# An earlier projection in stage two, and another order of VectorE's lifts and folds, in a two-layer graph kernel

## The chip, the cores and the metric

One core of a Trainium2 chip runs the whole program. The metric is the device time in microseconds, the median of three runs. Before the change it is 809.05 us (808.74 to 811.07). The profile shows one execution of its own.

## What is computed

`x` is 4096 x 128, `adj` is 4096 x 4096 with positive entries at about one place in a thousand and on the diagonal. Everything is fp32.

```python
def layer0(x, evals, evecs, t):               # evecs is adj
    x_spec = einsum('nk,nc->kc', evecs, x)
    coefs = exp(-evals * clip(t[0], 1e-08))[:, None]
    return einsum('nk,kc->nc', evecs, coefs * x_spec)

def layer1(x, adj, W, a):
    Wh = x @ W
    e = leaky_relu((Wh @ a[:128])[:, None] + (Wh @ a[128:])[None, :], 0.2)
    e = where((adj > 0) | eye(N), e, -9e15)
    return softmax(e, axis=1) @ Wh

x = layernorm(x + layer0(x, evals, adj, t))
x = layernorm(x + layer1(x, adj, W, a))
```

## The kernel before

The program has three stages, each written out by hand for five instruction streams (TensorE, VectorE, ScalarE, GpSimd and SP, which issues loads and stores) that meet at semaphores. There is no scheduler: the order of the calls is the order on each engine.

**Stage one** (0 to about 187 us) streams `adj` in and forms the spectrum.

**Stage two** (about 187 to 523 us) goes through `adj` again in eight groups `g` of 512 rows, each in 32 steps `k`. A step turns a 512 x 128 block on TensorE (`L729`), ScalarE copies it out of PSUM (`L957`), and TensorE multiplies the block of three steps before it into the group's sum (`back_product`, `L620`). In the last group no block is split, so VectorE has no step work. From the copied block ScalarE (`L923`, even steps) and GpSimd (`L504`, odd steps) write the int8 mask, which SP stores to DRAM (`write_mask`). While group `g` runs, group `g - 1` is finished in given steps:

- `copy_sum` and `turn_sum` bring the sum to rows; VectorE's `finish_back` adds `x` and takes the statistics; GpSimd's `invert` makes 1/std; ScalarE's `centre` and `scale_rows` make the normalised rows, released as `x1_ready`.
- `turn_rows` (`L640`), `copy_x1T`, `project_src` (`L651`), `keep_src`, `project_values` (`L661`), `keep_values`: the rows times the weights. `keep_values` releases `values_ready`.
- VectorE's `keep_dst` takes four small tables from the same PSUM bank and releases `dst_ready` for the group's four tiles.

**Stage three** attends. Its scores are laid out as 32 tiles `t` of 128 source nodes by four column chunks `c` of 1024 destinations. One tile goes through:

- a *lift*, 128 x 1024. VectorE does it in one operation (`lift`, `L1141`), or ScalarE's `bend` and GpSimd's `lift` (`L527`) do it for the tiles in `POOL_TILES` (27, 29 and 31 in chunk 0);
- `add_mask(c, j)`, a DMA with addition that GpSimd issues (`L534`) for the tile pair `j` = tiles 2j and 2j+1. It waits for both lifts;
- `exponent` on ScalarE (`L929`), and `attend` on TensorE (`L760`, two matmuls, four rows of the profile), about 1.72 us per tile.

The lifts need a *shift* for each column, from the smallest score under the mask. It comes from *folds*: VectorE's `take_nearest` (`L1193`, 128 x 1024) folds one tile's int8 mask bytes and its `minus_dst` into `nearest`. A task `(c, j)` is the two folds of a tile pair in chunk `c`. SP loads the task's mask bytes (*pens*, 256 KB, `load_pens`, `L403`) into one of eight places, once the task that used the place before has been folded. From group seven's tasks to the end of the first part the places go 0, 1, 4, 7 in turn; 4 and 7 lie in `turned_pens`, 0 and 1 in `pens`. After the last fold of a chunk TensorE turns `nearest` (`turn_nearest`, `L701`), VectorE takes the minimum (`find_least`, `L1147`), TensorE spreads it (`spread_least`, `L710`), and VectorE makes the shift (`make_shift`, `L1155`, `L1159`) and keeps it for GpSimd (`keep_shift`, `L1176`). GpSimd's lifts wait for `keep_shift`.

Chunk 0's tiles 0 to 23 are lifted with a first shift, from the 24 tiles folded by then; the others with the true one. `join_sums` (`L1262`) puts the two parts together when TensorE has ended chunk 0, and the tasks of `LATE_TASKS` can be folded only after it.

The tables that set the order here: `BACK_TASKS[g]` and `FOLD_STEPS[g]`, which task's folds stand in which step of group `g`; `FIRST_TASKS`, folded behind stage two in the code that begins with `lifts(12, 13)`; `LIFT_STEPS`, the steps of the last group at which VectorE lifts tiles 0 to 11. A tile's lift must not come before the turns of its slot of `work` are done: tiles 8 to 11 wait for step 23 and tiles 12 to 15 for step 31 of the last group. `load_pens` in stage two is called in SP's loop over the quarters of a group, behind `write_mask` in the last group.

## Time and profile before

| | us |
|---|---|
| median of three runs | 809.05 |
| lowest, highest | 808.74, 811.07 |
| the profiled execution, whole | 808.1 |
| its span, first to last instruction | 806.4 |
| mean granted TensorE clock | 0.985 of full |
| TensorE matmul busy | 759.5 (94%) |
| VectorE busy | 645.3 (80%) |
| ScalarE busy | 601.2 (75%) |
| GpSimd busy | 413.7 (51%) |

Of the profile, times are microseconds from the start of the span. PE is TensorE, DVE VectorE, ACT ScalarE, POOL GpSimd, and SPq the queue of SP. A row of a timeline merges equal instructions that follow each other; in brackets stands the idle time of the engine before it and what ended it. A DMA share near 1 means that all 16 DMA engines had packets in work throughout.

### The profile page before, as it was taken

The page shows a single profiled execution, that of the slowest core. Times are in us where ns is not written, and L with a number is a line of the kernel's source. Part 1 is how long each engine was busy: PE and PEld are TensorE (multiplying, and loading weights), DVE is VectorE, ACT ScalarE, POOL GpSimd, SP SyncE. Part 2 cuts the span into 40 slices and gives each one's busy share as a digit, 9 for nine tenths or more (in the row PEclk, how much of TensorE's full clock was granted, in tenths as well). Part 3 has the DMA queues.
Part 4 walks back from the last instruction along what each step waited for, and adds up shares of the span by engine and source line. Part 5 has one row for each costly group of instructions (what it writes and reads, how often), then busy time and mean ns, then how long its engine had stood idle before and what let it go on. Part 6 is the DMA issues. An engine that isn't in the chain of part 4 may idle for free.

```text
span 806.4 us, 10842 instructions
## 1 busy us (share of the span) xinstructions
PE 759.5 (94%) x3366; PEld 522.4 (65%) x3366; DVE 645.3 (80%) x887; ACT 601.2 (75%) x886; POOL 413.7 (51%) x296
## 2 busy tenths in 40 slices
PE   8999999999999999999999999999988698989994
PEld 6788888888888888778886565545433253444441
DVE  5999999998765776779899979689868988989703
ACT  6788888887877878667776667859876777887572
POOL 1000000004676776667776758821975779679901
PEclk9999999999999999999999999999999989999998
DMA  9999999997889998879979885995999999999993
GB/s 340 416 416 416 416 416 417 416 411 279 270 290 294 297 316 267 288 278 315 346 255 349 273 291 159 286 269 142 271 301 302 275 296 300 294 288 286 286 286 92
DMA packets 100516, 246.05 MB, mean 305 GB/s; under 512 B 5842, under 2 KB 59252, under 8 KB 84212
## 3 DMA queue, kind: packets, MB, share of 16 engines
q1 hardware_dynamic: 90912, 178.28, 61.5%
q0 software_dynamic: 9216, 67.11, 30.5%
q8 instruction: 22, 0.36, 0.2%
q14 instruction: 26, 0.21, 0.1%
q10 hardware_dynamic: 340, 0.08, 0.0%
HBM read 174.15 MB, written 20.97 MB: 242 GB/s over the span
## 4 chain that ended last, share of the span: by engine, by line
PE 50%; DMA 13%; issue 13%; POOL 11%; DVE 8%; ACT 2%; SPq 1%; DVEq 0%; POOLq 0%; ACTq 0%
PE ps L581 21%; PE ps L626 12%; PE ps L729 9%; DMA mask_dram<-mask 4%; PE ps L620 4%; DMA turned_pens<-mask_dram 4%; POOL late_rows L527 4%; DMA late_rows<-mask_dram 4%; POOL mask L504 3%; DVE nearest L1193 2%; POOL work L527 2%; PE ps L760 2%; DVE ps L1200 1%; DMA work<-mask_dram 1%; POOL work L534 1%
## 5 line engine op out<-in xcount | busy, mean ns | idle before, releaser
L504 POOL TENSOR_SCALAR mask<-adjT_high 128x512 int8<-128x512 f32 x104 | 170.4, 1639 | 261.2 <-ACT adjT_high L957 250.4
L1036 DVE TENSOR_TENSOR adjT_low<-ps,adjT_high 128x512 fp32r<-128x512 f32 x200 | 133.8, 685 | 56.5 <-ACT adjT_high L957 55.8
L1036 DVE TENSOR_TENSOR split_low<-work,split_high 128x1024 fp32r<-128x1024 f32 (+1 forms) x129 | 156.3, 1217 | 16.2 <-ACT split_high L839 4.5
L729 PEld LDWEIGHTS ps<-ident,work 128*128 128x128 f32 x1024 | 127.2, 141 | 50.0 <-issue 26.7
L839 ACT ACTIVATE split_high<-work 128x1024 fp32r<-128x1024 f32 x127 | 134.3, 1061 | 32.8 <-PE ps L581 25.4
L957 ACT ACTIVATE adjT_high<-ps 128x512 fp32r<-128x512 f32 x200 | 117.3, 599 | 49.4 <-PE ps L729 45.4
L729 PE MATMUL ps<-ident,work 128*128 128x128 f32 x1024 | 153.5, 273 | 0.0
L760 PE MATMUL ps<-work,values 128*128 128x512 f32 x256 | 114.2, 596 | 8.9 <-ACT work L929 8.9
L760 PE MATMUL ps<-late_rows,values 128*128 128x512 f32 x256 | 115.9, 609 | 3.2 <-ACT late_rows L929 3.2
L581 PE MATMUL ps<-split_high,adjT_high 128*128 128x512 f32 x256 | 101.4, 396 | 2.6 <-DVE split_low L1036 2.6
L626 PE MATMUL ps<-adjT_high,split_high 128*128 128x512 f32 x200 | 95.5, 478 | 6.6 <-DVE adjT_low L1036 6.3
L581 PE MATMUL ps<-split_high,adjT_low 128*128 128x512 f32 x256 | 100.8, 394 | 0.0
L581 PE MATMUL ps<-split_low,adjT_high 128*128 128x512 f32 x256 | 100.8, 394 | 0.0
L760 PEld LDWEIGHTS ps<-late_rows,values 128*128 128x128 f32 x256 | 49.2, 196 | 65.3 <-issue 55.7
L760 PEld LDWEIGHTS ps<-work,values 128*128 128x128 f32 x256 | 47.0, 190 | 67.2 <-issue 50.5
L929 ACT ACTIVATE work<-work,bias_dst 128x1024 f32<-128x1024 f32 x64 | 70.6, 1143 | 23.0 <-DMA work<-mask_dram 23.0
L929 ACT ACTIVATE late_rows<-late_rows,bias_dst 128x1024 f32<-128x1024 f32 x64 | 70.5, 1137 | 19.3 <-DMA late_rows<-mask_dram 19.3
L626 PE MATMUL ps<-adjT_low,split_high 128*128 128x512 f32 x200 | 79.1, 395 | 0.0
L626 PE MATMUL ps<-adjT_high,split_low 128*128 128x512 f32 x200 | 78.2, 391 | 0.0
L527 POOL TENSOR_TENSOR late_rows<-base_rows,late_rows 128x1024 f32<-128x1024 f32 x25 | 71.4, 2939 | 0.1
L527 POOL TENSOR_TENSOR work<-base_rows,work 128x1024 f32<-128x1024 f32 x22 | 64.3, 3104 | 7.5 <-DVE base_rows L1176 7.5
L923 ACT ACTIVATE mask<-adjT_high 128x512 int8<-128x512 f32 x96 | 60.1, 626 | 9.6 <-DMA mask_dram<-mask 9.5
(116 smaller groups left out, 1169.0 us busy)
## 6 DMA issues: line engine op xcount, KB each, us to landing
work<-in_adj SPq DMA_DIRECT2D x32, 2048.0 KB, 9.7
work<-in_adj SPq DMA_DIRECT2D x63, 1024.0 KB, 12.0
work<-mask_dram POOLq DMA_DIRECT2D x32, 1024.0 KB, 11.0
late_rows<-mask_dram POOLq DMA_DIRECT2D x32, 1024.0 KB, 8.6
mask_dram<-mask SPq DMA_DIRECT2D x64, 256.0 KB, 8.6
turned_pens<-mask_dram SPq DMA_DIRECT2D x34, 256.0 KB, 4.4
pens<-mask_dram SPq DMA_DIRECT2D x30, 256.0 KB, 4.8
x_rows<-in_x SPq DMA_DIRECT2D x32, 64.0 KB, 9.0
```

The lines of the kernel that those rows point to most:

```text
L504: nc.gpsimd.tensor_scalar(mask[:, batch % MASKS, first:first + GW], turned_part(g, k), 0.0, None, ALU.is_le).then_inc(masks_pool, 1)
L527: nc.gpsimd.tensor_tensor(halves(score_tile(t)), base_rows[:, c % 2, :, :], halves(score_tile(t)), ALU.subtract).then_inc(lifted_pool, 1)
L581: mm = nc.tensor.matmul(ps[:, 2 * q + b, :], xs[:, s, :], adjs[:, cols], start=(first and s == 0 and n == 0), stop=(last and s == SLOTS - ...
L620: nc.tensor.matmul(ps[:, 4 + g % 2, :], filtered[:, m, :], adjT_whole[:, m % 4, :], start=(m == 0), stop=(m == TILES - 1)).then_inc(adjT_u ...
L626: mm = nc.tensor.matmul(ps[:, 4 + g % 2, :], ys[:, m, :], adjs, start=(m == 0 and n == 0), stop=(m == TILES - 1 and n == 2))
L729: mm = nc.tensor.transpose(ps[:, k % 4, u * P:(u + 1) * P], work[:, s, c:c + P], ident[:, :])
L760: mm = nc.tensor.matmul(ps[:, bank + b, :], values[:, t, :], score_tile(t)[:, b * GW:(b + 1) * GW], start=(t in starts), stop=(t in stops))
L839: nc.scalar.activation(piece_parts(q)[0], work[:, s, q * PIECE:(q + 1) * PIECE], ACT.Copy)\
L923: nc.scalar.activation(mask[:, batch % MASKS, first:first + GW], turned_part(g, k), ACT.Relu, bias=1.0, scale=-1.0 / TINY).then_inc(masks_ ...
L929: nc.scalar.activation(score_tile(t), score_tile(t), ACT.Exp, bias=bias_dst[:, t:t + 1], scale=-SCALE)\
L957: nc.scalar.activation(part[:, k % 4, :], ps[:, k % 4, :], ACT.Copy)\
L1036: return nc.vector.tensor_tensor(low, whole, high.bitcast(fp32), ALU.subtract)
```

## The change

Three things are changed, and no operation is added or left out.

- In the last group (`g` = 7) the rows of group 6, the seventh, are finished sooner: `invert` in step 9 instead of 11, `centre` 10 instead of 11, `scale_rows` 12 instead of 13, `turn_rows` 14 instead of 16, `copy_x1T` 15 instead of 17, `project_src` 16 instead of 19, `keep_src` 17 instead of 20, `project_values` 18 instead of 23, `keep_values` 19 instead of 25, `keep_dst` 20 instead of 26.
- The tasks (1,12) and (1,13) go from `FIRST_TASKS` into the last group, and the folds there and the lifts of tiles 8 to 11 get other steps.
- Behind stage two VectorE does lifts 14 to 19, `keep_dst` and the folds of (0,14) and (0,15) first, then what chunk 0's shift needs, and the folds of (1,14) and (1,15) only after that shift. TensorE's second `turn_nearest` and `spread_least` stand two tiles later.

```diff
-        7: chunk_tasks(1, (10, 11)) + chunk_tasks(0, (12, 13)),
+        7: chunk_tasks(1, (10, 11)) + chunk_tasks(0, (12, 13)) + chunk_tasks(1, (12, 13)),
     }
-    FIRST_TASKS = chunk_tasks(1, (12, 13)) + chunk_tasks(0, (14, 15)) + chunk_tasks(1, (14, 15))
+    FIRST_TASKS = chunk_tasks(0, (14, 15)) + chunk_tasks(1, (14, 15))
...
-        7: (6, 7, 8, 11, 27, 28, 29, 30),
+        7: (6, 8, 10, 11, 20, 21, 22, 23, 26, 27, 29, 30),
...
# TensorE, project(g, k)
+                soon = g == GROUPS - 2
-                if k == 16:
+                if k == (14 if soon else 16):
                     turn_rows(g)
-                if k == 19:
+                if k == (16 if soon else 19):
                     project_src(g)
-                if k == 23:
+                if k == (18 if soon else 23):
                     project_values(g)
...
# TensorE, chunk 0
-                        if t == 14:
+                        if t == 16:
                             pe.wait_ge(shift_made, 2)
                             turn_nearest(1, 2)
-                        if t == 16:
+                        if t == 18:
                             spread_least(2)
...
-            LIFT_STEPS = (9, 10, 12, 13, 15, 16, 18, 19, 21, 22, 24, 25)
+            LIFT_STEPS = (9, 10, 12, 13, 15, 16, 18, 19, 24, 25, 26, 27)
...
-                    if k == 26 and g > 0:
+                    if k == (20 if g == GROUPS - 1 else 26) and g > 0:
                         keep_dst(g - 1)
...
# VectorE, behind stage two
-            lifts(14, 15)
+            lifts(14, 15, 16, 17, 18, 19)
+            keep_dst(GROUPS - 1)
             take_both(n)
-            lifts(16, 17)
             take_both(n + 1)
-            keep_dst(GROUPS - 1)
-            take_both(n + 2)
-            take_both(n + 3)
-            lifts(18, 19)
+            lifts(20, 21)
             for b in range(2):
                 find_least(1, b)
-            take_both(n + 4)
-            take_both(n + 5)
-            n += len(FIRST_TASKS)
+            lifts(22, 23)
...
             make_shift(0, 1)
-            lifts(20, 21)
+            lifts(24, 25)
+            take_both(n + 2)
+            take_both(n + 3)
+            n += len(FIRST_TASKS)
+            keep_shift(0)
+            lifts(26, 28)
             for b in range(2):
                 find_least(2, b)
-            lifts(22, 23)
-            keep_shift(0)
             nc.vector.tensor_tensor(first_shift, first_shift, shift, ALU.subtract).then_inc(shift_change, 1)
-            lifts(24, 25, 26, 28, 30)
+            lifts(30)
```

What this makes of the engines' rows, at three places. Line numbers of the changed kernel are one or two higher.

VectorE in the last group, from the lifts on, before (`work<-slope_src` is a lift, `nearest<-` a fold, `minus_dst<-ps` the first operation of `keep_dst`, `x_rows<-ps` the start of the last `finish_back`):

```order
L1141 SCALAR_TENSOR_TENSOR work<-slope_src,slope_dst,turned 128x1024 x10
L1124 TENSOR_SCALAR minus_dst<-ps 128x4
L1125 TENSOR_SCALAR steep_dst<-ps 128x4
L1126 TENSOR_SCALAR slope_dst<-ps 128x4
L1127 TENSOR_SCALAR bias_dst<-ps 128x4
L1193 SCALAR_TENSOR_TENSOR nearest<-turned_pens,minus_dst,nearest 128x1024 x4
L1141 SCALAR_TENSOR_TENSOR work<-slope_src,slope_dst,turned 128x1024 x2
L1113 TENSOR_TENSOR x_rows<-ps,x_rows 128x512
```

and now:

```order
L1143 SCALAR_TENSOR_TENSOR work<-slope_src,slope_dst,turned 128x1024 x6
L1126 TENSOR_SCALAR minus_dst<-ps 128x4
L1127 TENSOR_SCALAR steep_dst<-ps 128x4
L1128 TENSOR_SCALAR slope_dst<-ps 128x4
L1129 TENSOR_SCALAR bias_dst<-ps 128x4
L1195 SCALAR_TENSOR_TENSOR nearest<-turned_pens,minus_dst,nearest 128x1024 x4
L1143 SCALAR_TENSOR_TENSOR work<-slope_src,slope_dst,turned 128x1024 x3
L1195 SCALAR_TENSOR_TENSOR nearest<-pens,minus_dst,nearest 128x1024
L1143 SCALAR_TENSOR_TENSOR work<-slope_src,slope_dst,turned 128x1024
L1195 SCALAR_TENSOR_TENSOR nearest<-pens,minus_dst,nearest 128x1024 x3
L1143 SCALAR_TENSOR_TENSOR work<-slope_src,slope_dst,turned 128x1024 x2
L1115 TENSOR_TENSOR x_rows<-ps,x_rows 128x512
```

`keep_dst` and the folds of (0,12) and (0,13) now stand before lifts 8 to 11, and the four folds of (1,12) and (1,13) are new here.

VectorE behind stage two, from the last `keep_dst` to the true shift of chunk 0, before (`late_rows<-slope_src` is a lift, `least<-ps` the minimum, `base_rows<-ps` and `ps<-ps` the shift):

```order
L1127 TENSOR_SCALAR bias_dst<-ps 128x4
L1193 SCALAR_TENSOR_TENSOR nearest<-turned_pens,minus_dst,nearest 128x1024 x4
L1141 SCALAR_TENSOR_TENSOR late_rows<-slope_src,slope_dst,turned 128x1024 x2
L1147 TENSOR_REDUCE least<-ps 128x4 x2
L1193 SCALAR_TENSOR_TENSOR nearest<-pens,minus_dst,nearest 128x1024 x4
L1155 SCALAR_TENSOR_TENSOR base_rows<-ps,slope_src 128x512 x2
L1159 SCALAR_TENSOR_TENSOR ps<-ps,base_rows 128x512 x2
```

and now, up to `keep_shift`:

```order
L1129 TENSOR_SCALAR bias_dst<-ps 128x4
L1195 SCALAR_TENSOR_TENSOR nearest<-turned_pens,minus_dst,nearest 128x1024 x4
L1143 SCALAR_TENSOR_TENSOR late_rows<-slope_src,slope_dst,turned 128x1024 x2
L1149 TENSOR_REDUCE least<-ps 128x4 x2
L1143 SCALAR_TENSOR_TENSOR late_rows<-slope_src,slope_dst,turned 128x1024 x2
L1157 SCALAR_TENSOR_TENSOR base_rows<-ps,slope_src 128x512 x2
L1161 SCALAR_TENSOR_TENSOR ps<-ps,base_rows 128x512 x2
L1143 SCALAR_TENSOR_TENSOR late_rows<-slope_src,slope_dst,ps 128x1024 x2
L1195 SCALAR_TENSOR_TENSOR nearest<-pens,minus_dst,nearest 128x1024 x4
L1178 TENSOR_TENSOR base_rows<-ps,slope_src 128x1024
```

The four folds of (1,14) and (1,15) have gone from before the shift to between it and `keep_shift`. Both lists begin with `keep_dst`; four lifts that stood behind folds before it and after it now stand ahead of it.

SP's queue around the last mask writes (`mask_dram<-mask`), before:

```order
L388 DMA mask_dram<-mask 128x4x512 x4
L403 DMA turned_pens<-mask_dram 128x2048 x2
L449 DMA x_dram<-x_rows 128x4x128
L403 DMA pens<-mask_dram 128x2048 x2
L441 DMA x_rows<-x_dram 128x4x128
```

and now:

```order
L388 DMA mask_dram<-mask 128x4x512 x2
L403 DMA turned_pens<-mask_dram 128x2048
L388 DMA mask_dram<-mask 128x4x512 x2
L403 DMA turned_pens<-mask_dram 128x2048
L403 DMA pens<-mask_dram 128x2048 x2
L449 DMA x_dram<-x_rows 128x4x128
L441 DMA x_rows<-x_dram 128x4x128
```

The load of (0,14) has gone ahead of the last two mask stores, that of (0,15) is now the first behind them, and those of (1,14) and (1,15) stand before the store of the last rows.

## Rows read from the trace of the kernel before

**Rows 1.** The page: TensorE's busy share; the DMA queue of the adds.

```profile
PE 759.5 (94%) x3366; PEld 522.4 (65%) x3366; DVE 645.3 (80%) x887; ACT 601.2 (75%) x886; POOL 413.7 (51%) x296
...
q0 software_dynamic: 9216, 67.11, 30.5%
```

**Rows 2.** Timeline of TensorE: start, us, engine, line, operation, xcount [idle before <-releaser].

```profile
499.09 0.60 PE L640 MATMUL ps<-ident,x_rows 128*128 128x128 f32 x4
...
540.58 1.88 PE L760 MATMUL ps<-work,values 128*128 128x512 f32 x4
545.44 1.06 PE L701 MATMUL ps<-ident,nearest 128*128 128x128 f32 x8 [2.97 <-DVE nearest L1193]
...
549.77 1.95 PE L710 MATMUL ps<-ident,least 128*128 128x128 f32 x16
...
564.52 25.92 PE L760 MATMUL ps<-late_rows,values 128*128 128x512 f32 x60
592.62 3.70 PE L760 MATMUL ps<-work,values 128*128 128x512 f32 x8 [2.19 <-ACT work L929]
...
646.86 3.78 PE L710 MATMUL ps<-ident,least 128*128 128x128 f32 x16 [4.43 <-DVE least L1147]
```

**Rows 3.** The chain that ended last, 500 to 660 us: start, us, what.

```profile
525.91 16.66 DMA turned_pens<-mask_dram
...
580.41 10.99 DMA work<-mask_dram
...
598.62 13.08 DMA turned_pens<-mask_dram
```

**Rows 4.** Timeline of VectorE.

```profile
508.81 5.22 DVE L1141 SCALAR_TENSOR_TENSOR work<-slope_src,slope_dst,turned 128x1024 f32<-128x1024 f32 x4 [5.15 <-PE ps L729]
...
514.40 5.81 DVE L1193 SCALAR_TENSOR_TENSOR nearest<-turned_pens,minus_dst,nearest 128x1024 f32<-128x1024 int8 x4
...
524.86 0.69 DVE L1113 TENSOR_TENSOR x_rows<-ps,x_rows 128x512 f32<-128x512 f32 x1 [1.55 <-PE ps L633]
...
537.99 2.70 DVE L1193 SCALAR_TENSOR_TENSOR nearest<-turned_pens,minus_dst,nearest 128x1024 f32<-128x1024 int8 x2 [0.53 <-DMA turned_pens<-mask_dram]
542.59 2.70 DVE L1193 SCALAR_TENSOR_TENSOR nearest<-turned_pens,minus_dst,nearest 128x1024 f32<-128x1024 int8 x2 [1.90 <-DMA turned_pens<-mask_dram]
...
554.24 1.41 DVE L1155 SCALAR_TENSOR_TENSOR base_rows<-ps,slope_src 128x512 f32<-128x512 f32 x2
...
590.48 0.69 DVE L1262 TENSOR_TENSOR sumT<-ps,turned 128x512 f32<-128x512 f32 x1 [9.27 <-PE ps L760]
...
611.72 2.71 DVE L1200 SCALAR_TENSOR_TENSOR ps<-turned_pens,minus_dst,ps 128x1024 f32<-128x1024 int8 x2 [2.72 <-DMA turned_pens<-mask_dram]
```

**Rows 5.** Stretches: us, busy of PE, PEld, DVE, ACT, POOL, PEclk, DMA share, GB/s.

```profile
540.00:550.00 10.00, 7.03 (x25) 3.44 (x24) 7.97 (x8) 9.22 (x10) 0.86 (x1) 1.00 0.77 224
550.00:560.00 10.00, 10.00 (x42) 5.81 (x41) 9.39 (x11) 10.00 (x11) 0.34 (x1) 1.00 0.34 92
...
600.00:610.00 10.00, 9.44 (x25) 4.13 (x25) 8.63 (x7) 8.05 (x9) 6.56 (x4) 1.00 1.06 299
...
640.00:650.00 10.00, 5.57 (x20) 3.90 (x19) 7.86 (x10) 9.39 (x16) 9.24 (x7) 0.80 1.03 282
```

**Rows 6.** Timeline of GpSimd: two mask closings and two issues of adds.

```profile
507.62 1.48 POOL L504 TENSOR_SCALAR mask<-adjT_whole 128x512 int8<-128x512 f32 x1 [1.76 <-ACT adjT_whole L957]
510.13 2.50 POOL L504 TENSOR_SCALAR mask<-adjT_whole 128x512 int8<-128x512 f32 x1 [1.03 <-DVE work L1141]
...
547.98 0.86 POOL L534 DMA_DIRECT2D late_rows<-mask_dram  x1 [12.25 <-DVE late_rows L1141]
...
568.12 0.88 POOL L534 DMA_DIRECT2D late_rows<-mask_dram  x1 [1.29 <-DVE late_rows L1141]
```

**Rows 7.** Timeline of ScalarE: the last group's rows scaled, its values kept.

```profile
529.36 1.28 ACT L879 ACTIVATE x_rows<-x_rows,rstd 128x128 f32<-128x128 f32 x4 [0.91 <-POOL rstd L495]
...
534.77 0.59 ACT L898 ACTIVATE values<-ps 128x508 f32<-128x508 f32 x1 [0.97 <-PE ps L661]
```

13 lines of the change are left out of this document (7 added, 6 removed).

## The prediction, made before the changed kernel was timed

> **What bounds the kernel now.** I read the page's busy shares first, then the chain of waits, the busy time by stretches, and the engines' timelines between 499 and 650 us. TensorE is busy 94% of the span [rows 1], so the time is what TensorE does plus what it waits. Stage two ends near 523.5 us, and from there to 590.4 us TensorE attends column chunk 0. It runs back to back there except at one place of size, 2.97 us before the turn of chunk 0's minimum at 545.44, put down to a VectorE fold [rows 2]. The chain says where that fold comes from: a load of mask bytes, issued behind the mask writes of stage two, that lands 16.66 us after 525.91 [rows 3]. It is the second of two; the folds that read them start at 537.99 and 542.59, each after an idle stretch that ends with the DMA [rows 4]. So (0,14) lands near 537.9 and (0,15) near 542.5.
>
> Behind it lie two weaker limits. The DMA shares are 0.77 and 0.34 at 540 to 560 us while GpSimd has nothing to add, and 1.06 at 600 to 610 [rows 5]. GpSimd's adds for tiles 18/19 and 24/25 leave only at 547.98 and 568.12, since VectorE's lifts come late [rows 6]. In chunk 1 VectorE is the bound. It starts at 590.48, when TensorE has ended chunk 0 (its 9.27 us of idle end with TensorE), waits 2.72 us at 611.72 for another mask load, and TensorE waits for it up to the spread at 646.86 [rows 2, 4]. Hence everything behind 590 us hangs on when TensorE ends chunk 0, and on that 2.72.
>
> **Part one: the seventh group's rows sooner.** No operation is added. On TensorE the turn of the rows goes from step 16 to 14, the projections from 19 and 23 to 16 and 18. Now that turn stands at 499.09 [rows 2]; a step is 1.30 us, so step 14's place is 496.5, and the projections' are 499.5 and 503.0. ScalarE delivers a copy some 2.25 us after a step's turn begins when a mask closing stands between: for project_src at 499.2, for project_values at 502.7, 0.3 us before each is wanted; the rows are ready at about 495.1, 1.4 us before. Cost between 0 and 0.6 us if ScalarE misses the two; I take 0, as the slack is positive at each. The values, kept in step 25 so far, are kept in step 19, which is at 506.1.
>
> **Part two: VectorE in stage two.** Now VectorE idles 5.15 us before 508.81, for the turns that free the third slot of the work buffer [rows 4]. In the new order it ends lift 7 at 503.7 as before, waits for the values until 506.1, then does keep_dst (0.3), four folds of (0,12) and (0,13) (1.43 each by the row at 514.40), lifts 8 to 11 (1.28 each by the row at 508.81) and four folds of (1,12) and (1,13): 506.1 + 0.3 + 5.7 + 5.1 + 5.7 = 522.9, then lifts 12 and 13 at 1.2 to 1.6 each: 525.3 to 526.1. The last group's statistics start at 524.86 now [rows 4], so 0.5 to 1.2 later. ScalarE's scaling of those rows, 529.36 to 530.6 [rows 7], is wanted by TensorE behind its fourth tile, at 524.7 + 4 x 1.72 = 531.5: 0.9 us are spare. I take 0.5, nothing on the path; at the other end TensorE waits 0.3. Four folds, 5.4 us by the pair at 537.99, have moved from behind stage two into idle time.
> GpSimd closes masks beside this: 1.48 us with VectorE idle (507.62), 2.50 beside lifts (510.13, after 1.03 idle) [rows 6]. The first becomes 2.50 too and eats that idle, so the mask writes and the load behind them stay in place. The Trainium skill (SBUF — State Buffer, "Who interferes with whom") says that a VectorE operation with two SBUF inputs keeps GpSimd's reads out; the trace agrees, by 1.02 us of closing.
>
> **Part three: behind stage two.** Lifts 14 to 19 come before any fold: 525.3 + 2.2 (statistics) + 6 x 1.2 = 534.7. keep_dst needs the last values (534.77 + 0.6 [rows 7]): 535.4 to 535.8. The load of (0,14) is issued within stage two, before the last mask write; (0,15) takes the place of the first at 525.3. Its landing has the bounds 537.9 (first of the two now) and 542.5 (second) [rows 4]. It is first in its queue with the same writes ahead, so I take 538. Folds: (0,14) 535.8 to 538.5, (0,15) to 541.2. TensorE ends tile 8 at 540.58 + 1.72 = 542.3 [rows 2]: the wait of 2.97 is gone.
> Then TensorE: turn 0.9 (543.2), two tiles 3.4 (546.6), spread 1.8 (548.4), six tiles (558.7). VectorE: lifts 20, 21 to 543.6, minimum to 544.8, lifts 22, 23 to 547.2, waits for the spread, shift 2.65 (from 554.24 now [rows 4]) to 551.1, lifts 24, 25 to 553.5, four folds to 559.0. The second turn waits for the last fold, 0.5 us. keep_shift 560.2, lifts 26 and 28 to 562.6, minimum to 563.8; TensorE has done turn and tiles 17, 18 at 563.6: 0.3 us of wait. Spread to 565.6, and 13 tiles of 1.73 (60 matmul rows are 15 tiles in 25.92 us [rows 2]) to 588.1. Now it is 564.52 + 25.9 = 590.4. **Gain 2.3 us.** The supply holds: the add for tiles 24/25 leaves at about 562.6, 5.5 us sooner than now, and TensorE wants the tile 2.3 sooner.
>
> **Part four: chunk 1.** GpSimd's first add of chunk 1 leaves 5.1 us sooner than 580.41, so TensorE's 2.19 us of waiting at 592.62 go [rows 2, 3], but VectorE's folds start with the end of chunk 0 and stay the bound: 2.3. The load of 598.62 takes 13.08 us [rows 3], with the adds that leave from 580.41 on ahead of it. These get 2.8 us more of a lead. The load is wanted 13.08 - 2.72 = 10.4 us after its issue, so 2.8 us less backlog just bring it in. An add takes some 3.8 us of all 16 engines (the software queue's 30.5% of 806.4 us [rows 1], over 64 adds), so one add fewer in its way is enough. Bounds of this term: 0 and 2.72; I take 2.7, as adds that left up to 568 have gone into the DMA's lull too.
> **Sum:** 2.3 + 2.7 = 5.0 us off the profiled execution's 808.1 (span 806.4): 803.1. The median of the runs is 0.95 above it: 804.0. Chunks 2 and 3 shift as a whole.
>
> **Rivals.**
> A, as above, 804.0: chance 0.5.
> B, the wait at 611.72 stays, since the DMA is full there (share 1.06) whatever went before: 809.05 - 2.3 = 806.8. For it: the share; against it: the adds' lead. Chance 0.2.
> C, the load of (0,15) lands late, since the adds for tiles 16 to 19 now leave at 532 and 534.7, the second of them instead of 547.98 [rows 6]: one add more, 3.8 us, in its way. Landed 541.8, taken 544.7, TensorE waits 2.3 us; the folds of (1,14), (1,15) push the second turn too, and chunk 0 ends at 590.4. What is left is part four, 0 to 2.7: 809.05 to 806.3, say 808. Chance 0.13. By the Trainium skill (DMA: Bandwidth & Descriptors, "Queues, rings and completion order") each DMA engine goes round between its queues packet by packet, so this load would share with every add in flight. The trace bears it out as far as it goes: 16.66 us to landing with adds in flight [rows 3].
> D, slower: the same load lands behind 543.5. From there each us is one us more than now, because lifts 20 to 23, the shift, four folds and keep_shift stand behind it in VectorE's queue, and GpSimd's lift of tile 27 with the last four adds waits for keep_shift. At 547 (one queued add more): 812.5. Against it: it is first in its queue. Chance 0.07.
> E, more than said: TensorE's granted clock is 0.80 at 640 to 650 us, after it waited [rows 5]; the spread at 646.86 took 3.78 us against 1.95 at 549.77 [rows 2]. With fewer waits before it the clock may stay at 1.0: 1.8 us on the path and about 1.2 in the tiles behind it, 801.0. Chance 0.10.
>
> **How the numbers follow.** The likeliest is A, 804.0. The range runs from a little under E to C and the edge of D: 800.8 to 808.2. About 0.3%, 2.4 us, is what a measurement of this kernel can tell from no change, so "faster" is below 806.6: A, E and half of B, 0.70. Same: the rest of B and C, 0.23. Slower: D, 0.07.
>
> **What would show it.** Right: TensorE's idle before the first turn of the minimum (545.44 now) is under 0.5 us; the add of tiles 18/19 leaves by 536; chunk 0 ends at 588 +/- 0.5; VectorE's folds near 606.5 in chunk 1 wait for no load. Wrong: TensorE waits at the projections of the last group (over 0.3 us), (0,15) lands after 540, the wait for a mask load in chunk 1 stays, or TensorE waits for exponents in tiles 24 to 31.

## The result, and the profile after

The changed kernel takes **802.6 us** (median of 20 runs, 800.23 to 805.46), the kernel before 808.17 us in 20 runs beside them (801.9 to 812.25). The ratio estimated from all these runs is 0.994, with a 95% interval of 0.9923 to 0.9957: faster, by 0.4 to 0.8%. (It is not the quotient of the two medians, which is 0.993.) The profiled execution took 802.57 us with a span of 800.8 us, against 808.1 and 806.4 before.

A difference of two spans is no measure of the change alone, since both kernels drift a little in code that is the same in both. So the document compares lengths of **stretches** with fixed events at their ends:

- *last group*: from TensorE's turn of `nearest` at the start of the last group (476.24 before, 474.18 after) to its last turn of sums in stage two.
- *A*: from there to `join_sums`, VectorE's first operation on the finished sums of chunk 0.
- *B*: from there to the spread of the next minimum, the spread at 646.86 in [rows 2].
- *C*: from there to the end of the span.

The last turn of sums stands here in TensorE's timeline before (start, us, engine, line, operation, xcount, [idle before <-releaser]):

```profile
524.16 0.66 PE L633 MATMUL ps<-ident,sumT 128*128 128x128 f32 x4 [0.69 <-ACT sumT L885]
```

TensorE's timeline after, with the rows that answer to [rows 2]:

```profile
494.44 0.60 PE L640 MATMUL ps<-ident,x_rows 128*128 128x128 f32 x4
...
522.11 0.66 PE L633 MATMUL ps<-ident,sumT 128*128 128x128 f32 x4 [0.69 <-ACT sumT L886]
522.60 7.03 PE L761 MATMUL ps<-work,values 128*128 128x512 f32 x16
530.09 0.66 PE L640 MATMUL ps<-ident,x_rows 128*128 128x128 f32 x4 [0.46 <-ACT x_rows L880]
...
540.92 1.04 PE L702 MATMUL ps<-ident,nearest 128*128 128x128 f32 x8
541.80 3.60 PE L761 MATMUL ps<-work,values 128*128 128x512 f32 x8
545.23 1.95 PE L711 MATMUL ps<-ident,least 128*128 128x128 f32 x16
...
558.28 1.06 PE L702 MATMUL ps<-ident,nearest 128*128 128x128 f32 x8 [0.80 <-DVE nearest L1195]
...
594.31 3.70 PE L761 MATMUL ps<-work,values 128*128 128x512 f32 x8 [0.17 <-ACT work L931]
...
641.10 3.78 PE L711 MATMUL ps<-ident,least 128*128 128x128 f32 x16 [6.12 <-DVE least L1149]
```

The wait of 2.97 us before the first turn of the minimum is gone. In its place stand two small ones that were not there, 0.46 at the projection rows and 0.80 before the second turn. VectorE's timeline after, for [rows 4]:

```profile
504.09 0.16 DVE L1126 TENSOR_SCALAR minus_dst<-ps 128x4 f32<-128x4 f32 x1 [3.35 <-ACT values L899]
...
516.97 4.92 DVE L1195 SCALAR_TENSOR_TENSOR nearest<-pens,minus_dst,nearest 128x1024 f32<-128x1024 int8 x3
...
524.27 0.68 DVE L1115 TENSOR_TENSOR x_rows<-ps,x_rows 128x512 f32<-128x512 f32 x1
...
534.02 0.16 DVE L1126 TENSOR_SCALAR minus_dst<-ps 128x4 f32<-128x4 f32 x1 [0.28 <-ACT values L899]
...
534.48 5.54 DVE L1195 SCALAR_TENSOR_TENSOR nearest<-turned_pens,minus_dst,nearest 128x1024 f32<-128x1024 int8 x4
...
587.31 0.69 DVE L1264 TENSOR_TENSOR sumT<-ps,turned 128x512 f32<-128x512 f32 x1 [10.13 <-PE ps L761]
...
603.13 5.55 DVE L1202 SCALAR_TENSOR_TENSOR ps<-turned_pens,minus_dst,ps 128x1024 f32<-128x1024 int8 x4
```

Four folds in a row at 534.48 and again at 603.13, with no wait for mask bytes between them: both loads for which VectorE waited at 537.99 and 542.59 in [rows 4] are in time, and so is the one of chunk 1, for which it waited 2.72 us at 611.72. The load of (0,15), in the queue of SP and in the list of issues (xcount, KB, us from issue to landing):

```profile
524.37 0.49 SPq L403 DMA_DIRECT2D turned_pens<-mask_dram  x1
```

```profile
turned_pens<-mask_dram SPq DMA_DIRECT2D x1, 256.0 KB, 8.9
```

It lands at 533.3, some 3.9 us before the fold that reads it begins (534.48 + half of 5.54). The stretches:

| stretch (us) | before | after | after - before |
|---|---|---|---|
| start of the program to the last group | 476.24 | 474.18 | -2.06 |
| last group | 47.92 | 47.93 | 0.0 |
| A, to the join | 66.32 | 65.20 | -1.12 |
| B, to chunk 1's spread | 56.38 | 53.79 | -2.59 |
| C, to the end | 159.54 | 159.70 | +0.16 |
| span | 806.4 | 800.8 | -5.6 |

So of the 5.6 us between the two profiles 2.06 stand before the first instruction that the change touches. They are drift between two executions, not the change; the twelve kernels of the experiments come to that point between 471.89 and 475.79 us. What is left is 3.55 us, -1.12 in A, -2.59 in B and +0.16 in C, and the forecast had said 5.0 (2.3 and 2.7). The medians differ by 5.6 us too, but the interval of the ratio reaches down to 0.4%, 3.5 us, and three experiments below whose A and B are those of the changed kernel (e8, e10, e12) have ratios of 0.9954, 0.9944 and 0.9957, which is 3.5 to 4.5 us. So the whole times do not speak against 3.55 us; whether the change brings more than that, no profile here shows.

### The profile page after: what moved, and what is told of

It reads as the page before. It is cut to its first block and busy times, and to the rows that moved or that the text cites. A ratio compares the mean times of both kernels' runs of the same rounds, so it can differ in the third digit from the quotient of the medians.

```text
span 800.8 us, 10842 instructions
## 1 busy us (share of the span) xinstructions
PE 755.6 (94%) x3366; PEld 519.4 (65%) x3366; DVE 644.4 (80%) x887; ACT 600.6 (75%) x886; POOL 411.4 (51%) x296
## 5 line engine op out<-in xcount | busy, mean ns | idle before, releaser
L504 POOL TENSOR_SCALAR mask<-adjT_high 128x512 int8<-128x512 f32 x104 | 167.5, 1612 | 262.1 <-ACT adjT_high L959 251.0
## 6 DMA issues: line engine op xcount, KB each, us to landing
work<-in_adj SPq DMA_DIRECT2D x63, 1024.0 KB, 12.8
```

Of the source, the lines that this page charges most:

```text
L504: nc.gpsimd.tensor_scalar(mask[:, batch % MASKS, first:first + GW], turned_part(g, k), 0.0, None, ALU.is_le).then_inc(masks_pool, 1)
```

## The experiments

All stretches and waits are from one profile each; "first turn" and "second turn" are TensorE's waits before its turns of `nearest` behind stage two, "load" VectorE's longest wait for mask bytes in B. The ratio is the time of a kernel's runs over that of runs of the kernel before on the same chip, with its 95% interval. Behind it stand 20 runs of the changed kernel, 7 to 12 of each experiment, and only 2 of e11.

| kernel | A | B | C | first turn | second turn | load | ratio |
|---|---|---|---|---|---|---|---|
| before | 66.32 | 56.38 | 159.54 | 2.97 | 0 | 2.72 | 1 |
| after | 65.20 | 53.79 | 159.70 | 0 | 0.80 | 0 | 0.994 [0.9923, 0.9957] |
| e1, rows sooner alone | 70.86 | 56.30 | 159.42 | 5.58 | 0 | 2.67 | 1.007 [1.0034, 1.0106] |
| e2, parts one and two | 63.82 | 55.23 | 159.76 | 0 | 0 | 1.59 | 0.9966 [0.9948, 0.9984] |
| e3, order alone | 72.09 | 53.77 | 160.41 | 0 | 6.46 | 0 | 1.0042 [1.0015, 1.007] |
| e4, turn two tiles sooner | 69.63 | 53.76 | 160.23 | 0 | 4.23 | 0 | 1.0028 [1.0005, 1.005] |
| e5, two copies ahead | 66.18 | 53.78 | 160.01 | 0.79 | 0.80 | 0 | 0.9975 [0.9955, 0.9994] |
| e11, eight copies ahead | 75.59 | 53.79 | 160.00 | 8.55 | 0.80 | 0 | 1.0101 [1.0038, 1.0164] |
| e6, one task later | 65.20 | 51.16 | 164.11 | 0 | 0.80 | 0 | 0.9973 [0.9943, 1.0003] |
| e7, statistics sooner | 66.35 | 53.77 | 159.99 | 0 | 0.81 | 0 | 0.9963 [0.9941, 0.9985] |
| e8, chunk 1's adds held | 65.20 | 53.78 | 160.48 | 0 | 0.80 | 0 | 0.9954 [0.993, 0.9977] |
| e10, adds of 20 to 23 held | 65.20 | 53.78 | 159.79 | 0 | 0.80 | 0 | 0.9944 [0.9907, 0.9981] |
| e12, both held | 65.19 | 53.77 | 160.19 | 0 | 0.80 | 0 | 0.9957 [0.9928, 0.9985] |
| e9, a third order | 63.82 | 53.78 | 160.59 | 0 | 0 | 0 | 0.9935 [0.991, 0.996] |

The last group took 47.91 to 47.93 us in every kernel.

### Which part of the change does it

**e1, part one alone**: the seventh group's rows sooner, the old tasks and the old order.

```diff
# before, with only this
+                soon = g == GROUPS - 2
-                if k == 16:
+                if k == (14 if soon else 16):
                     turn_rows(g)
...
-                    if k == 26 and g > 0:
+                    if k == (20 if g == GROUPS - 1 else 26) and g > 0:
                         keep_dst(g - 1)
```

> Part one alone: group 6's rows are finished and projected sooner in the last group, keep_dst stands in step 20; the folds and lifts stay where they were before the change. My theory (the sooner projection only makes room, it has no price and no gain of its own): from the turn of chunk 7's minimum to the last turn_sum of stage two 47.9 us as in both kernels, from that turn_sum to join_sums 66.3 us and from there to the spread of chunk 2's minimum 56.4 us as before; time within 0.3% of before. Rival (the projection sooner stalls TensorE on ScalarE): the last group grows by 0.3 to 0.6 us. Rival (half the gain comes from here): 2 us or more faster.

It is slower, 1.007, which neither the theory nor a rival had. The last group costs nothing, as forecast for part one, and B stays, but A grows by 4.54 us. VectorE's timeline of e1, the fold of (0,14), and TensorE's, the first turn:

```profile
537.79 2.70 DVE L1195 SCALAR_TENSOR_TENSOR nearest<-turned_pens,minus_dst,nearest 128x1024 f32<-128x1024 int8 x2 [3.38 <-DMA turned_pens<-mask_dram]
542.14 2.70 DVE L1195 SCALAR_TENSOR_TENSOR nearest<-turned_pens,minus_dst,nearest 128x1024 f32<-128x1024 int8 x2 [1.65 <-DMA turned_pens<-mask_dram]
```

```profile
544.99 1.94 PE L702 MATMUL ps<-ident,nearest 128*128 128x128 f32 x8 [5.58 <-DVE nearest L1195]
546.73 4.65 PE L761 MATMUL ps<-work,values 128*128 128x512 f32 x8
```

The fold of (0,14), which begins when its load has landed, stands 16.67 us after the last turn of sums (521.12 in e1), where before it stood 13.83 after it (537.99 - 524.16), so it is 2.84 late. Part of that lateness starts on GpSimd. Its opening of the last mask's diagonal, in the timelines of GpSimd before, in e1, and after:

```profile
523.17 1.04 POOL L515 TENSOR_SCALAR_AFFINE_SELECT mask<-mask 128x128 int8<-128x128 int8 x4
```

```profile
520.21 2.01 POOL L515 TENSOR_SCALAR_AFFINE_SELECT mask<-mask 128x128 int8<-128x128 int8 x4
```

```profile
520.26 3.00 POOL L515 TENSOR_SCALAR_AFFINE_SELECT mask<-mask 128x128 int8<-128x128 int8 x4
```

Before, VectorE is idle beside most of it (1.55 us up to 524.86 in [rows 4]). In e1 VectorE lifts for the first two thirds of it, after the change it folds and lifts all through it. VectorE is later in e1 for this reason: the projection of the values, some 0.9 us of TensorE, stood behind the turns of step 23 and now stands ahead of them. That brings these turns, for which lifts 8 to 11 wait, 0.88 us nearer to the last turn of sums (the lifts begin 14.47 us before it at 506.65, and 15.35 before it at 508.81 in [rows 4]). The mask store and the load behind it come 1.7 us later against the last turn of sums in e1 (the load issued at 523.95, 2.83 behind 521.12) than before (525.32, 1.16 behind 524.16). The other 1.2 us of the 2.84 are in the transfer (13.8 us to landing against 12.6). So in e1 sooner rows only make VectorE busy at the wrong time: the two loads behind the mask stores come late, and both stand on the path. The change escapes since it issues the load of (0,14) ahead of those stores.

The wait costs more than its length. Of the 4.54 us, 2.61 are the wait (5.58 - 2.97). TensorE's granted clock by stretches in e1 (us, busy of PE, PEld, DVE, ACT, POOL, PEclk, DMA share, GB/s):

```profile
530.00:540.00 10.00, 9.41 (x28) 4.31 (x26) 6.35 (x10) 3.61 (x5) 0.86 (x1) 1.00 1.05 298
540.00:550.00 10.00, 5.01 (x14) 3.23 (x15) 8.08 (x9) 10.00 (x11) 0.86 (x1) 0.66 0.56 172
```

The mean clock is 0.66 of full speed in the stretch with the wait, so TensorE ran there in part at the lower of its two levels, 1.2 GHz. The turn takes 1.94 us where it takes 1.06 in [rows 2], and the two tiles behind it 4.65 where they take 3.60 after the change. That is 1.9 us more.

**e2, parts one and two**: the sooner rows and the new tasks and steps in the last group, with the old order behind stage two.

```diff
# before, with part one, BACK_TASKS, FIRST_TASKS and the steps as changed, and
             lifts(14, 15)
-            take_both(n)
             lifts(16, 17)
-            take_both(n + 1)
             keep_dst(GROUPS - 1)
-            take_both(n + 2)
-            take_both(n + 3)
+            take_both(n)
+            take_both(n + 1)
             lifts(18, 19)
...
-            take_both(n + 4)
-            take_both(n + 5)
+            take_both(n + 2)
+            take_both(n + 3)
```

> Parts one and two: the tasks (1,12), (1,13) are folded within the last group, but behind stage two VectorE keeps the old order (lifts 18, 19 behind the folds, all folds before the shift) and TensorE's second turn stays behind tile 14. My theory (what counts is that the load of (0,15) is the first behind the mask writes and that four folds are gone from there): the wait before the first turn is under 0.5 us, from the last turn_sum to join_sums 65.2 us +/- 0.6 as in the changed kernel, and the wait for a mask load in chunk 1 is gone too: 3.5 us faster than before. Rival (the new order behind stage two is needed): 66 us or more up to join_sums, and the wait in chunk 1 stays: at most 1 us faster.

TensorE waits before neither turn, and A is 63.82 us: 1.38 less than with the whole change, and less than the 64.6 to 65.8 expected. B is 55.23, 1.44 more, by a wait of 1.59 us for a mask load, which was expected to be gone, in VectorE's timeline:

```profile
605.53 2.71 DVE L1202 SCALAR_TENSOR_TENSOR ps<-turned_pens,minus_dst,ps 128x1024 f32<-128x1024 int8 x2 [1.59 <-DMA turned_pens<-mask_dram]
```

A and B together are 119.05 us in e2 and 118.99 with the change. Part three, the new order behind stage two, thus moves 1.4 us from B to A and is worth nothing in sum. Parts one and two bring 3.65 of the 122.70 us that A and B took before. The two ratios, 0.9966 and 0.994, have intervals that overlap. What e2 does not separate is the four folds from the loads: moving the tasks also puts the load of (0,14) ahead of the mask stores and that of (0,15) first behind them. Of the 2.97 us that TensorE waited before, VectorE's own two waits for loads (0.53 and 1.90 in [rows 4]) make 2.43, so most of it can be laid to the loads.

**e3, part three alone**: before, with the new order; as (1,12) and (1,13) then still wait behind stage two, eight folds stand between the shift and `keep_shift`. As (0,14) and (0,15) go first in `FIRST_TASKS`, they also take the places in `pens` that come free early, and are loaded early.

```diff
# before, with the changed order behind stage two and TensorE's later turn, and
-    FIRST_TASKS = chunk_tasks(1, (12, 13)) + chunk_tasks(0, (14, 15)) + chunk_tasks(1, (14, 15))
+    FIRST_TASKS = chunk_tasks(0, (14, 15)) + chunk_tasks(1, (12, 13)) + chunk_tasks(1, (14, 15))
```

> Part three alone, with the old stage two: (1,12) and (1,13) stay behind stage two and are folded with (1,14), (1,15) between the first true shift and keep_shift. The loads of (0,14), (0,15) then use places that are free early, so no load is late. My theory: the wait before the first turn is gone, but eight folds (10.9 us) stand before the second turn instead of four, which makes TensorE wait about 6 us there; from the last turn_sum to join_sums 69.5 to 70.5 us, 3 to 4 more than before; in chunk 1 the wait for a load (2.7 us) is gone, so the whole is 0.5 to 1.5 us slower than before. Rival (the late load was all): 3 to 5 us faster than before.

TensorE's timeline shows the second turn late:

```profile
562.19 1.94 PE L701 MATMUL ps<-ident,nearest 128*128 128x128 f32 x8 [6.46 <-DVE nearest L1193]
```

A is 5.8 us longer than before (3 to 4 expected; the turn at 1.94 us shows the lower clock again), and the whole kernel 0.42% slower. The order alone, with the early loads, removes the first turn's wait and makes a longer one of the second; it needs the four folds gone that part two moves. The wait for a load in B is gone, as expected.

**e4, the turn two tiles sooner**: the changed kernel with TensorE's second turn and spread back at their old tiles.

```diff
-                        if t == 16:
+                        if t == 14:
                             pe.wait_ge(shift_made, 2)
                             turn_nearest(1, 2)
-                        if t == 18:
+                        if t == 16:
                             spread_least(2)
```

> The changed kernel, with TensorE's second turn of the minimum and its spread back behind tiles 14 and 16. My theory: TensorE comes to that turn 3.4 us sooner but must wait for the last fold of (1,15) all the same, so its wait there grows from 0.8 to about 4.2 us and chunk 0 ends 3.4 us later: 68.6 us from the last turn_sum to join_sums, and the time is 3 to 3.5 us more than the changed kernel's. Rival (slack elsewhere takes it up): under 1 us.

```profile
556.36 1.94 PE L702 MATMUL ps<-ident,nearest 128*128 128x128 f32 x8 [4.23 <-DVE nearest L1195]
```

That is TensorE's timeline: 3.43 us more of wait, as expected, and again a turn of 1.94 us, at a granted clock of 0.83 in 550 to 560. A is 4.43 longer, where 3.4 were expected: the clock takes the other 1.0. Two tiles are 3.44 us, so the later turn is there for the new order and nothing else.

### What a late load costs, rivals C and D

The forecast's rivals C and D both had the load of (0,15) land late. **e5** and **e11** make it late with two and eight copies of 256 KB from DRAM to DRAM ahead of it in its queue. They are added work that nothing reads.

```diff
+                if (c, j) == (0, 15):
+                    for i in range(AHEAD):
+                        sp.dma_start(spare_dram[i, :, :, :], mask_dram[0, 0, :, :, :]).then_inc(spare_done, 16)
```

> The changed kernel, with two spare copies of 256 KB from DRAM to DRAM put in SP's queue just ahead of the load of (0,15); nothing reads them. Two things are asked: what a late load costs in the new order, and whether TensorE's clock multiplies it. In the changed kernel the load has landed when its fold begins, 15.0 us after the last turn_sum. My theory: the copies delay its landing by 5 to 10 us, VectorE waits for it, TensorE's wait before the first turn is the delay minus about 1 us, and once that wait is beyond some 5 us the granted clock falls to half for the turn and the next tiles, 1.9 us more, as in the run of part one alone: from the last turn_sum to join_sums 70 to 77 us instead of 65.2, the whole 5 to 11 us slower than the changed kernel. Rival (the new order shields TensorE from the load): under 67 us.

> The changed kernel with eight spare copies of 256 KB, instead of two, ahead of the load of (0,15). Two copies made it land about 2 us later than the changed kernel needs it, and chunk 0 grew by 0.98 us. Theory: eight put it 8 to 12 us behind that, and TensorE's wait before the first turn becomes 6 to 10 us; from there the clock matters: TensorE is granted about half for the turn and the two tiles behind it, so that chunk 0 grows by the wait and 1.9 us: 73 to 78 us from the last turn_sum to join_sums instead of 65.2. Rival (a wait costs just its length): the growth equals the growth of the wait within 0.5 us.

VectorE's timelines, at the fold of (0,15), of e5 and of e11:

```profile
538.54 2.70 DVE L1202 SCALAR_TENSOR_TENSOR nearest<-turned_pens,minus_dst,nearest 128x1024 f32<-128x1024 int8 x2 [1.84 <-DMA turned_pens<-mask_dram]
```

```profile
548.39 2.70 DVE L1202 SCALAR_TENSOR_TENSOR nearest<-turned_pens,minus_dst,nearest 128x1024 f32<-128x1024 int8 x2 [9.60 <-DMA turned_pens<-mask_dram]
```

and TensorE's first turn in e11, and its stretches there:

```profile
551.24 1.94 PE L709 MATMUL ps<-ident,nearest 128*128 128x128 f32 x8 [8.55 <-DVE nearest L1202]
```

```profile
540.00:550.00 10.00, 2.69 (x7) 0.91 (x5) 1.48 (x2) 8.99 (x10) 0.00 (x0) 0.89 1.03 306
550.00:560.00 10.00, 8.76 (x35) 5.86 (x36) 7.75 (x8) 7.19 (x7) 1.71 (x2) 0.77 0.96 273
```

In e5 the turn waits 0.79 us and A is 0.98 longer: nearly one for one. That is far from the 70 to 77 us expected for A, though the copies did delay the landing by 5.7 us (16.9 us behind the last turn of sums against 11.2): the expectation had taken the landing to coincide with the fold, and there were 3.9 us between them. Nor does it take a wait of some 5 us for the clock to fall: e4's of 4.23 was enough. In e11 it waits 8.55 and A is 10.39 longer, the 8.55 and 1.8 by the lower clock, as in e1. VectorE's wait is 1.05 us longer than TensorE's in both (1.84 and 0.79; 9.60 and 8.55), so with the change the load may land up to 1.05 us after VectorE wants it, 5.0 us later than it did, before TensorE waits. What D says of the cost is borne out: each microsecond behind that deadline costs about one. A long wait costs some 1.8 more by the clock, which D had not counted. C and D did not happen, since the load was there in time. That adds in its way can make it late, as C has it, these copies do not test.

### Is chunk 1 VectorE's, and is there room behind it

**e6**: one fold task goes from chunk 1 to chunk 2, in the changed kernel.

```diff
-    LATE_TASKS = {1: chunk_tasks(2, range(THIRD, PAIRS)) + chunk_tasks(3, range(4)), 2: chunk_tasks(3, range(4, PAIRS))}
+    LATE_TASKS = {1: chunk_tasks(2, range(THIRD, PAIRS)) + chunk_tasks(3, range(3)), 2: chunk_tasks(3, range(3, PAIRS))}
...
-    LATE_STEPS = {1: (7, 8, 9, 11, 12, 13, 15, 16, 18, 20, 22, 24),
-                  2: (0, 2, 4, 6, 8, 10, 12, 14, 16, 18, 20, 22)}
+    LATE_STEPS = {1: (7, 8, 9, 11, 12, 13, 15, 16, 18, 20, 22),
+                  2: (0, 2, 4, 6, 8, 10, 12, 13, 14, 16, 18, 20, 22)}
```

> The changed kernel, with one task, (3,3), folded in chunk 2 instead of chunk 1. My theory (VectorE bounds chunk 1, while in chunk 2 it idles 3.2 us for TensorE's turn of the attended rows): from join_sums to the spread of chunk 2's minimum 51.1 us instead of 53.8, and the rest stays within 0.5 us of 159.7, so 2.2 to 2.7 us faster than the changed kernel. Rival (DMA or TensorE bounds chunk 1): 53.5 us or more there. Rival (chunk 2 is as full): the rest grows by 2 to 3 us, no gain.

B falls by 2.63 us, about the 2.7 of the task's two folds, so VectorE bounds chunk 1. C grows by 4.41, more than even the rival had (2 to 3). VectorE waits for five mask loads in chunk 2 (0.35 to 1.71 us), the longest of them this row of its timeline:

```profile
675.75 2.71 DVE L1202 SCALAR_TENSOR_TENSOR ps<-pens,minus_dst,ps 128x1024 f32<-128x1024 int8 x2 [1.71 <-DMA pens<-mask_dram]
```

and waits for none there after the change. TensorE has waits that it did not have (1.17, 0.52, 0.29 and 0.63 us up to 700), and a lower clock behind one that it had in both. Its rows after the change and in e6, and a stretch of e6:

```profile
668.96 10.57 PE L761 MATMUL ps<-work,values 128*128 128x512 f32 x24 [2.21 <-ACT work L931]
```

```profile
664.26 12.21 PE L761 MATMUL ps<-work,values 128*128 128x512 f32 x24 [2.21 <-ACT work L931]
```

```profile
660.00:670.00 10.00, 7.79 (x15) 3.17 (x14) 8.76 (x8) 7.68 (x9) 9.71 (x7) 0.83 1.05 300
```

The same 24 matmul rows take 1.64 us more in e6. After the change the granted clock is 1.00 from 660 to 680. So chunk 2 has no room for a task: the DMA share is 1.05 there, with the change and without it, and VectorE's loads come late.

### The 0.46 us at the projection rows

**e7**: the last group's statistics one lift sooner.

```diff
-            lifts(12, 13)
+            lifts(12)
             for _ in finish_back(GROUPS - 1):
                 pass
-            lifts(14, 15, 16, 17, 18, 19)
+            lifts(13, 14, 15, 16, 17, 18, 19)
```

> The changed kernel, with the last group's sum and statistics put between lifts 12 and 13 instead of behind 13. In the changed kernel TensorE waits 0.46 us for the last normalised rows, since VectorE came to them 1.5 us later than before the change. My theory: that wait is gone and chunk 0 is 0.3 to 0.5 us shorter (64.7 to 64.9 us from the last turn_sum to join_sums), less than the whole time can show. Rival (the wait comes from GpSimd's root or ScalarE): it stays at 0.4 or more.

The statistics start 1.24 us sooner (522.91 against 524.27, with the last turn of sums 0.12 sooner), and yet TensorE waits 1.60 us for the rows instead of 0.46 and A is 1.15 longer: the theory was wrong, and the rival right that the wait comes from GpSimd. GpSimd's timeline of e7:

```profile
526.96 0.87 POOL L534 DMA_DIRECT2D work<-mask_dram  x1 [2.96 <-DVE work L1143]
527.53 2.16 POOL L495 TENSOR_TENSOR rstd<-var,half 128x4 f32<-128x4 f32 x1
```

The scaling of the rows needs GpSimd's `rstd` (`L495`), and in GpSimd's order an add stands ahead of it that waits for lift 13. With the lift behind the statistics, the add comes late, and `rstd` with it. `rstd` starts at 526.63 after the change. To save the 0.46 us, GpSimd's order would have to change too; that was not tried.

### Why the wait in chunk 1 went

The forecast's reason was the lead of GpSimd's adds: those of chunk 1 leave 13.3 us before the join after the change (574.01), 10.07 before. **e8** takes that lead away, by holding GpSimd's lift of tile 1 of chunk 1 back until 24 tiles of chunk 0 are used.

```diff
                         if t in POOL_TILES[c]:
+                            if (c, t) == (1, 1):
+                                pool.wait_ge(probs_used, 24)
                             lift(c, t)
```

> The changed kernel, with GpSimd's first lift of chunk 1 held until TensorE has attended 24 tiles of chunk 0. This takes back the lead of GpSimd's adds and nothing else: the first add of chunk 1 leaves about 9 us before join_sums instead of 13.3 (10.1 before the change). My theory (the wait for a mask load in chunk 1 is backlog of adds): the load of the sixth task of the chunk lands 11 to 14 us after its issue instead of 7.7, VectorE waits 1.5 to 3.5 us for it near 20 us behind join_sums, and from join_sums to the spread of chunk 2's minimum it takes 55.5 to 57 us instead of 53.8; up to join_sums nothing changes (65.2). Rival (the wait went for another cause, such as the loads of (1,14), (1,15) being earlier): 53.8 us, no wait.

The first add of chunk 1 left 8.9 us before the join, nearer to it than before the change, and the wait did not come back. The load in question had landed 7.2 us after its issue, against 13.1 before and 7.7 after. **The lead of chunk 1's adds alone is not the cause.** The next suspects were the adds of tiles 20 to 23. Reckoned from the join they leave 14 us sooner with the change (542.71 and 546.30, before 559.66 and 563.47), into the DMA's lull. **e10** holds them until 31 us before the join (for 22/23 that is still 3.7 us sooner than before the change), and **e12** holds both.

```diff
# e10; e12 has this and e8's
+                    if (c, j) == (0, 10):
+                        pool.wait_ge(probs_used, 16)
                     add_mask(c, j)
```

> The changed kernel, with GpSimd's add for tiles 20/21 held until TensorE has attended 16 tiles (about 31 us before join_sums instead of 44.6; 30.8 before the change). The add for 22/23 follows it, later adds stay. The lead of chunk 1's adds alone was shown not to be the cause of the wait for a mask load in chunk 1; this asks whether those two adds are, which left in a time when the DMA was idle. New theory: with them back, the DMA is full from then on, the backlog is two adds (7.6 us) larger when the sixth load of chunk 1 is issued, and VectorE waits 1 to 3 us for it: 55 to 57 us from join_sums to the spread instead of 53.8. Rival (it is the order of the loads on SP): no wait, 53.8 us.

> The changed kernel with both holds at once: the add of tiles 20/21 waits for 16 attended tiles, and the first lift of chunk 1 on GpSimd for 24. Held alone, neither brought the wait for a mask load in chunk 1 back: the longest landing of a load into the turned places was 7.2 us with chunk 1's adds held and 9.7 us with the adds of 20 to 23 held, against 7.7 in the changed kernel, 11.9 in the run of parts one and two and 13.1 before, and a load may take 10.4. Theory (backlog is additive: it needs the late adds of 20 to 23 and the short lead together, as both kernels with the wait have them): the longest landing is 11 us or more, VectorE waits 0.5 to 3.5 us for a load, 54.5 to 57 us from join_sums to the spread. Rival (something else of the old order behind stage two, such as when SP's loads of (1,14), (1,15) and of x go): no wait, 53.8 us.

The wait came back in neither. The issues of mask loads at that place (tiles, engine, operation, xcount, KB, us to landing), after the change, in e8 and in e12:

```profile
turned_pens<-mask_dram SPq DMA_DIRECT2D x1, 256.0 KB, 7.7
```

```profile
turned_pens<-mask_dram SPq DMA_DIRECT2D x1, 256.0 KB, 7.2
```

```profile
turned_pens<-mask_dram SPq DMA_DIRECT2D x1, 256.0 KB, 9.7
```

| | before | e1 | e2 | after | e8 | e10 | e12 | e9 |
|---|---|---|---|---|---|---|---|---|
| load to landing, us | 13.1 | 13.0 | 11.9 | 7.7 | 7.2 | 9.7 | 9.7 | 6.5 |
| VectorE's wait for it, us | 2.72 | 2.67 | 1.59 | 0 | 0 | 0 | 0 | 0 |
| chunk 1's fourth add lands, us behind the join | 12.8 | 12.8 | 12.4 | 10.2 | 9.8 | 12.0 | 12.1 | 8.8 |

The load may take about 10.4 us before VectorE waits (13.08 - 2.72, [rows 3, 4]). Holding the adds of 20 to 23 costs 2.0 us of landing, so it counts when they leave, but that is 37% of the 5.4 us between before and after. The rest is not explained by what was held. Two differences between the kernels with a wait and those without were not touched: the adds of tiles 18/19, which leave 42.5 us ahead of the join before and 53.3 after, and those of 24 to 31, of which the first leaves 22.4 us ahead of it before and in e2, and 25.6 after and in e12.

The last line of the table is the landing of the last add that leaves ahead of the join. It rests on rows of GpSimd's issues such as this one before, issued at 589.17 (in e12 the add issued at 585.91 takes 12.2 us):

```profile
work<-mask_dram POOLq DMA_DIRECT2D x1, 1024.0 KB, 14.1
```

The later that add lands, the longer the load takes, and steeply at the end: 0.3 us between e12 and e2 go with 2.2 us of landing. e3 (7.9 us behind the join, the load 5.4) and e4 (4.8 and 4.1) fit the same order. So backlog of adds, which the forecast named, remains the likely cause in kind; but this is a relation between rows and no experiment, and it does not say which of the earlier adds makes the last one late.

So **the cause of the 2.59 us in B stays open**. The wait goes with the new order behind stage two (it is there in e1 and e2, and gone in e3, which has the order alone), and neither of the two groups of adds that were held, nor both, brings it back.

### A third order

**e9** keeps parts one and two. It folds (1,14) and (1,15) before chunk 0's shift, as before the change, puts `keep_shift` right behind the shift, and leaves TensorE's second turn at its old tile. Lifts 22 to 30 come behind that.

```diff
# after, behind stage two
             lifts(20, 21)
...
-            lifts(22, 23)
+            take_both(n + 2)
+            take_both(n + 3)
+            n += len(FIRST_TASKS)
...
             make_shift(0, 1)
-            lifts(24, 25)
-            take_both(n + 2)
-            take_both(n + 3)
-            n += len(FIRST_TASKS)
             keep_shift(0)
-            lifts(26, 28)
+            lifts(22, 23)
             for b in range(2):
                 find_least(2, b)
+            lifts(24, 25)
             nc.vector.tensor_tensor(first_shift, first_shift, shift, ALU.subtract).then_inc(shift_change, 1)
-            lifts(30)
+            lifts(26, 28, 30)
```

> The changed kernel with a third order behind stage two: lifts 20, 21 still go ahead of the folds of (1,14), (1,15), these stand ahead of the true shift again, keep_shift comes directly behind the shift, and TensorE's second turn and spread are back behind tiles 14 and 16. My theory (chunk 0 is as short as with the old order, 63.8 us, since no fold stands before the second turn when TensorE comes to it, and the DMA's backlog is small since the adds leave early): from the last turn_sum to join_sums 63.6 to 64.0 us, from there to the spread of chunk 2's minimum 53.8: 1.4 us less than the changed kernel. Rival (the wait for a mask load returns with any order that folds before the shift, as it did in the run of parts one and two): 55.2 us there, no gain.

TensorE's timeline of e9 has neither turn waiting:

```profile
538.62 1.04 PE L702 MATMUL ps<-ident,nearest 128*128 128x128 f32 x8
...
551.58 1.04 PE L702 MATMUL ps<-ident,nearest 128*128 128x128 f32 x8
```

A is 63.82, as in e2, and B 53.78, as after the change, both as expected: 1.39 us less than the change in A and B together, both gains at once. C is 0.89 longer in this profile. The median, 801.08 us (0.9935), is the lowest of all kernels here, but its interval, 0.991 to 0.996, covers the change's own 0.994: by whole times the two cannot be told apart.

## Why the prediction was right or wrong

The forecast was 804.0 us with a range of 800.8 to 808.2, and the median is 802.6: faster, as case A had it. The profile met the sum almost exactly (802.57 against 803.1), but partly by luck: 2.06 us of drift in unchanged code make up for a gain of the change itself that is 3.55 and not 5.0. The forecast also started from 809.05, the median of three runs; that of 20 is 808.17. The steps:

- **Part one costs nothing**: right. The last group is 47.93 us against 47.92. The turn of the rows stands 27.67 us before the last turn of sums (494.44 and 522.11), and the forecast's place, 496.5, was 27.66 before 524.16. VectorE could start `keep_dst` at 504.09, which is 506.14 in the old profile's time (2.05 later), forecast 506.1. What the step did not see is that alone it would have made the kernel slower by 4.5 us in A (e1).
- **Part two, folds in idle time**: right in kind. The four folds left the path, and e2 shows that parts one and two together carry the gain in A (63.82). The folds beside GpSimd's closings took 1.64 us each (4.92 for three) where I had taken 1.43, and the statistics started 2.16 us behind the last turn of sums against 0.70 before: 1.46 late, outside the 0.5 to 1.2. The spare 0.9 was used up and TensorE waited 0.46 us at 530.09, beyond the 0.3 of my other end, and so one of the signs that I had named for being wrong. Nor did the mask writes stay in place: the last are issued 1.26 us behind the last turn of sums (523.37), before 0.15 (524.31), since I had counted GpSimd's closings beside VectorE and not the opening of the diagonal, which took 3.00 us.
- **The load of (0,15) at 538, the first turn's wait gone**: the wait is gone, but the landing was outside my bounds of 537.9 and 542.5. It came at 533.3, in the old profile's time 535.3, 8.9 us after its issue where the first of the two loads took 12.6 before. I had reckoned with the same writes ahead of it and left the adds out; of the two adds that left just ahead of it before (524.16, two), one now leaves behind it (524.89), and the 3.7 us are about the 3.8 of one add. That it was this add is not shown. C and D failed on this; e5 and e11 show what a late landing would have cost. The adds of tiles 18/19 left at 534.04 (536.1 in the old time), forecast by 536.
- **The second turn waits 0.5 us**: it waited 0.80. A is 1.26 us longer than forecast (65.20 against 588.1 - 524.16 = 63.94): 0.67 by which the first turn came later (18.81 us behind the last turn of sums, forecast 18.14; 0.46 of it is the wait for the rows), 0.30 at the second turn, and 0.29 in small differences of the rest. **This is the term that was mis-sized: 2.3 forecast, 1.12 measured.** With the second turn not waiting, in e2 and e9, A is 1.38 shorter. Chunk 0 ended at 587.3, in the old profile's time 589.4, outside the 588 +/- 0.5 that I had named as the sign of being right.
- **Part four, the 2.72 us wait**: the size is right, 2.7 forecast and 2.59 measured in B; **the cause, "2.8 us less backlog just bring it in" by the lead of chunk 1's adds, is wrong**: e8 takes 4.4 us of lead away (13.3 to 8.9) and no wait returns. There is less backlog, 2.6 us by the fourth add's landing (12.8 to 10.2), but it comes with part three by a way that stays open, and the load landed 5.4 us sooner for it and not 2.8. So rival B fell, but not by the argument given against it. TensorE's 2.19 us of waiting at 592.62 are 0.17 now, as said.
- **Part three, the order**: I counted it as part of both gains. In the runs it takes 1.38 in A and gives 1.44 in B.
- **Rival E, the clock stays up**: it fell. The spread took 3.78 us again, behind a wait of 6.12 us instead of 4.43, and the stretches after the change show why:

```profile
625.00:640.00 15.00, 6.80 (x22) 3.03 (x20) 14.60 (x26) 10.69 (x14) 12.12 (x10) 0.90 1.05 298
640.00:650.00 10.00, 8.90 (x26) 5.92 (x27) 7.21 (x9) 5.55 (x9) 5.20 (x5) 0.63 1.02 282
```

TensorE is busy 6.80 of the 15 us up to 640. Since VectorE bounds chunk 1, TensorE coming sooner only waits more. What E had in mind exists all the same: in e6, where VectorE ends chunk 1 sooner, the wait is 1.82 us and the spread takes 2.05.

## What to carry to other kernels

Compare profiles by stretches between fixed events, one of them ahead of the first changed instruction: here 2.06 of the 5.6 us between two spans was drift in code that was the same. A step that only moves work sooner can cost more than it brings, if it makes one engine busy beside another on whose transfer the path waits; ask of each moved block what it now lies beside. And test the reason for a wait's end by taking just that reason away: here one that gave the right size was still the wrong one.
